# Attention as one stream of units over all pairs of sequences, with a list of steps of its own for each engine

### Which function is being tuned?

```python
def _L0_xattn_ref(x, context, mask, W_q, W_k, W_v, W_o, b_o):   # x is normed, 16 x 224 x 512; context 16 x 750 x 384
    q = (x @ W_q).reshape(b, n, HEADS, DIM_HEAD)                # 8 heads of 64
    k = (context @ W_k).reshape(b, j, HEADS, DIM_HEAD)
    v = (context @ W_v).reshape(b, j, HEADS, DIM_HEAD)
    sim = jnp.einsum('bihd,bjhd->bhij', q, k) * scale
    sim = jnp.where(mask[:, None, None, :], sim, max_neg)
    attn = jax.nn.softmax(sim, axis=-1)
    out = jnp.einsum('bhij,bjhd->bihd', attn, v).reshape(b, n, INNER)
    return out @ W_o + b_o
...
x = x + _L0_xattn_ref(_layernorm(x), ctx_768, mask_BxS2_bk0, ...)
x = x + _L0_ffn_ref(_layernorm(x), L0_ffn_Wr, L0_ffn_W1, L0_ffn_W2)   # router, top 2 of 8 experts
```

### What was edited?

The one list gives way to four: TensorE, ScalarE, VectorE and GpSimd each have a list for the first pair, for a middle pair and for the end. A step name is a kind and a number; unit numbers below zero are units of the pair before. In a middle iteration the units 12 to 15 and the tail (wo, ap, tt, lg, lt) of the pair before are worked among the first units of the pair at hand. fs, fa, fp and fl are the layer norm's steps for the next pair, tl and ap those for the tail, bi the bias, mb the mask, w a chunk of weights, u GpSimd's step of a unit. The tail's transpositions tt now use the two banks psJ of the projections instead of psT; lt, the small transpositions behind lg, is a step of its own. The weights are loaded in the order wk, wq, wv, wo, and the chunks of wv and wo are split within the first pair's iteration. v0 and v1 are made in a pair's own iteration, and no longer ahead of it.

```diff
-PARTS = {"wv": (0, CCH), "wq": (CCH, DCH), "wk": (CCH + DCH, CCH), "wo": (2 * CCH + DCH, DCH)}
+PARTS = {"wk": (0, CCH), "wq": (CCH, DCH), "wv": (CCH + DCH, CCH), "wo": (2 * CCH + DCH, DCH)}
...
-PRO_ORDER = [("fx", 0), ("fx", 1), ("fx", 2), ("fx", 3), ("fc", 0), ("fc", 1), ("fc", 2), ("v", 0), ("v", 1), ("q", 0), ("k", 0)]
-ITER_ORDER = [("v", 2), ("v", 3), ("q", 1), ("k", 1), ("q", 2), ("k", 2), ("q", 3), ("k", 3),
-              ("fx", 0), ("fx", 1), ("fx", 2), ("fx", 3), ("fc", 0), ("fc", 1), ("fc", 2), ("v", 0),
-              ("wo", 0), ("wo", 1), ("wo", 2), ("wo", 3), ("v", 1),
-              ("tt", 0), ("tt", 1), ("q", 0), ("tt", 2), ("tt", 3), ("k", 0), ("lg", 0)]
-SPLIT_AT = {("fc", 0): "wv", ("fc", 2): "wq", ("v", 1): "wk"}
-NPRO, NITER = len(PRO_ORDER), len(ITER_ORDER)
...
+PE_STEPS = order("""
+    t-3 q1 o-4 s0 k1 t-2 o-3 s1 t-1 v0 v1 s2 o-2 t0 s3 o-1 wo0 s4 t1 wo1 k2 o0 t2 s5 v2 o1 wo2 v3
+    s6 q2 t3 wo3 o2 t4 s7 tt0 q3 k3 o3 s8 t5 tt1 s9 fc0 o4 fx0 t6 o5 s10 tt2 tt3 t7
+    s11 o6 fc1 t8 lg0 fx1 s12 o7 lt0 t9 s13 fc2 o8 fx2 t10 s14 o9 fx3 t11 s15 k0 q0 o10 t12 o11
+""")
+ACT_STEPS = order("""
+    q1 t-3 t-2 k1 s0 o-4 o-3 t-1 v0 s1 v1 s2 t0 s3 t1 o-2 o-1 o0 k2 s4 v2 t2 v3 o1 o2 q2 s5 t3 t4
+    s6 q3 k3 t5 s7 fc0 o3 fx0 s8 o4 t6 t7 s9 fc1 o5 t8 o6 s10 s11 fx1 t9 fc2 fx2 s12 o7 o8 fx3
+    s13 o9 t10 t11 k0 o10 s14 q0 t12 s15 o11
+""")
+DVE_STEPS = order("""
+    o-4 t-3 q1 s0 k1 s1 fs0 o-3 t-2 t-1 v0 s2 v1 o-2 s3 fs1 fs2 t0 wo0 fs3 s4 wo1 ap0 fa0 o-1 t1 k2 ap1
+    s5 v2 fp0 t2 fp1 wo2 v3 fp2 ap2 s6 fp3 q2 wo3 o0 o1 tt0 s7 ap3 t3 t4 q3 k3 tt1 s8 t5 fc0 o2 fx0 o3
+    s9 t6 tt2 o4 tt3 t7 s10 fc1 s11 lg0 t8 o5 lt0 fx1 s12 t9 fc2 o6 s13 fx2 s14 o7 fx3 o8
+    s15 o9 t10 t11 k0 t12 q0 o10 o11 mb0
+""")
+POOL_STEPS = order("""
+    u0 u1 u2 tl0 u3 tl1 fl0 u4 tl2 u5 tl3 u6 u7 u8 u9 u10 u11 bi0 bi1 u12 u13 u14 bi2 bi3 u15
+""")
+PE_FIRST = order("""
+    s0 s1 q1 s2 k1 v0 s3 t0 v1 s4 t1 o0 v2 s5 t2 o1 v3 q2 s6 t3 o2 k2 s7 t4 o3 q3 s8 t5 o4 k3
+    s9 t6 fc0 o5 s10 t7 fc1 o6 fx0 s11 t8 o7 fc2 fx1 s12 t9 o8 fx2 s13 t10 o9 fx3 s14 t11 o10 k0 s15 t12 q0 o11
+""")
+ACT_FIRST = order("""
+    s0 w7 s1 w8 q1 w9 s2 k1 v0 t0 s3 v1 t1 s4 o0 w10 v2 t2 s5 o1 w11 v3 q2 t3 s6 o2 w12 k2 t4 s7 o3 w13 q3 t5 s8 o4 k3
+    t6 s9 fc0 o5 t7 s10 fc1 o6 fx0 t8 s11 o7 fc2 fx1 t9 s12 o8 fx2 t10 s13 o9 fx3 t11 s14 o10 k0 t12 s15 q0 o11
+""")
+DVE_FIRST = order("""
+    s0 w7 s1 w8 q1 w9 s2 k1 v0 s3 t0 v1 s4 t1 o0 w10 v2 fs0 s5 t2 o1 w11 v3 fs1 q2 s6 t3 o2 w12 k2 fs2 fs3 s7 t4 fa0 o3 w13 q3
+    s8 t5 o4 k3 s9 t6 fc0 fp0 o5 fp1 s10 t7 fc1 fp2 o6 fp3 fx0 s11 t8 o7 fc2 fx1 s12 t9 o8 fx2 s13 t10 o9 fx3 s14 t11 o10 k0
+    s15 t12 mb0 q0 o11
+""")
+POOL_FIRST = order("u0 u1 u2 u3 u4 u5 u6 u7 fl0 u8 u9 u10 u11 bi0 u12 bi1 u13 bi2 u14 bi3 u15")
+PE_END = order("t-3 o-4 t-2 o-3 wo0 t-1 o-2 wo1 o-1 wo2 tt0 wo3 tt1 tt2 tt3 lg0 lt0")
+ACT_END = order("t-3 o-4 t-2 o-3 t-1 o-2 o-1")
+DVE_END = order("t-3 o-4 t-2 o-3 wo0 t-1 o-2 wo1 o-1 ap0 wo2 ap1 tt0 wo3 ap2 tt1 ap3 tt2 tt3 lg0 lt0")
+RINGED = ("q", "k", "v", "fx", "fc", "wo", "tt", "lg")
 SPLIT = ("fx", "fc", "v", "q", "k")
-HPRO = NPRO
-HITER = sum(k in SPLIT for k, _ in ITER_ORDER)
-LAST_ORDER = ITER_ORDER[:8] + [x for x in ITER_ORDER if x[0] in ("wo", "tt", "lg")]
-NU = 16
-LT = 3
-
-
-FRONT = [("fx", 0), ("fx", 1), ("fx", 2), ("fx", 3), ("fc", 0), ("fc", 1), ("fc", 2)]
-
-
-def steps(nxt):
-
-    out = [("s", 0), ("s", 1), ("v", 2), ("v", 3), ("s", 2)]
-    for u in range(3, NU):
-        if u in (3, 6, 10):
-            hp = {3: 1, 6: 2, 10: 3}[u]
-            out += [("q", hp), ("k", hp)]
-        out.append(("s", u))
-        out.append(("t", u - LT))
-        if u - LT - 1 >= 0:
-            out.append(("o", u - LT - 1))
-        if nxt and u > 10:
-            out.append(FRONT[u - 11])
-    out += [("t", 13), ("o", 12)] + FRONT[5:6] * nxt
-    out += [("t", 14), ("o", 13)] + FRONT[6:7] * nxt
-    out += [("t", 15), ("o", 14), ("o", 15)]
-    out += [("v", 0)] * nxt + [("wo", 0), ("wo", 1), ("wo", 2), ("wo", 3)]
-    out += [("v", 1)] * nxt + [("tt", 0), ("tt", 1)] + [("q", 0)] * nxt + [("tt", 2), ("tt", 3)]
-    out += [("k", 0)] * nxt + [("lg", 0)]
-    return out
-
-
-def split_steps(nxt):
-
-    out = steps(nxt)
-    for n in range(len(out) - 1):
-        if out[n][0] == "s" and out[n + 1][0] == "t":
-            out[n], out[n + 1] = out[n + 1], out[n]
-    return out
+OF_NEXT = order("fx0 fx1 fx2 fx3 fc0 fc1 fc2 q0 k0 fs0 fs1 fs2 fs3 fa0 fp0 fp1 fp2 fp3 mb0 fl0")
+def steps(prev, nxt, first, middle, end):
+    if not prev:
+        return first
+    if nxt is None:
+        return end
+    return middle if nxt else [x for x in middle if x not in OF_NEXT]
...
+PRO_ORDER = order("fc0 fc1 fc2 fx0 fx1 fx2 fx3 k0 q0")
+SPLIT_AT = {("fx", 0): "wk", ("k", 0): "wq"}
...
-        def bank(p, nxt, kind, i):
-
-            if kind == "tt":
-                return psT[i % 2]
-            return psJ[(PRO_ORDER.index((kind, i)) if p is None else order(nxt).index((kind, i)) + NPRO) % 2]
+        def bank(p, prev, nxt, kind, i):
+
+            first = 0 if p is None or not isinstance(p, int) else ring_start(p)
+            return psJ[(first + index(p, prev, nxt, kind, i)) % 2]
...
+            def load_ahead(p):
+
+                sp.wait_ge(proj_mm, ring_start(p) - 2)
+                load_front(sp, T, A, p + 1)
+                sp.wait_ge(mbias, p + 1)
+                load_mask(p + 1)
+
+            def rows_out(p, prev, nxt):
+
+                sp.wait_ge(proj_done, ring(p, prev, nxt, "wo", TP - 1) + 1)
+                sp.dma_start(rows(A["out"][0:NTOK, :], p - 1), xr[:]).then_inc(x2_out, 16)
+                sp.wait_ge(xn2_done, TP * p)
+                sp.dma_start(rows(A["xn2"], p - 1), xn2[:]).then_inc(xn2_out, 16)
+                sp.wait_ge(x2_out, 16 * p)
+                held(sp, passed, xn2_out, 16 * p)
+
+            def load_rows(p):
                 sp.dma_start(xr[:], rows(A["x"], p)).then_inc(xr_in, 16)
...
+                    elif kind == "fl":
                         front_ln(p + 2)
-                for t in range(TP):
-                    rstd(TP * p + t + 1, var2, mv2[:, t, 1:2], rs2[:, t:t + 1], eps2, rs2_done, 1)
+                    elif kind == "tl":
+                        tail_ln(p, i)
+                    else:
+                        if i == 0:
+                            pool.wait_ge(xr_in, 16 * p + 16)
+                        nc.gpsimd.tensor_tensor(xr[:, i, :], xr[:, i, :], T["bias"][:], ALU.add).then_inc(biased, 1)
...
                 elif kind == "wo":
                     if i == 0:
-                        pe.wait_ge(o_lo, NU // 2 * p + NU // 2)
+                        pe.wait_ge(w_lo, WCH)
+                    if i % 2 == 0:
+                        pe.wait_ge(o_lo, NU // 2 * p - 1 + i // 2)
...
-                    pe.wait_ge(xn2_done, TP * p + i + 1)
+                    pe.wait_ge(xn2_done, TP * p - TP + i + 1)
...
+                    elif kind == "lt":
+                        out = bank(p, prev, nxt, "lg", 0)
+                        held(pe, passed, lg_copied, p)
+                        for t in range(TP):
+                            mm = nc.tensor.transpose(out[0:R, TP * R + t * E:TP * R + (t + 1) * E], lgT[:, t * R:(t + 1) * R], ident[0:E, 0:E])
+                        mm.then_inc(lg_t, 1)
...
-                if kind == "v" and i == 0:
+                if kind == "q":
                     pe.wait_ge(zeros, 6)
-                proj(None, True, kind, i, 1)
-            iteration(0, True)
+                proj(None, False, True, kind, i, 1)
+            iteration(0, False, True)
             with pe.Fori(1, NPAIR - 1) as p:
-                iteration(p, True)
-            iteration(NPAIR - 1, False)
+                iteration(p, True, True)
+            iteration(NPAIR - 1, True, False)
+            iteration(NPAIR, True, None)
```

More of the change, by code:

```diff
@@ L188, in split_steps, with order @@
-def split_steps(nxt):
-    out = steps(nxt)
-    for n in range(len(out) - 1):
-        if out[n][0] == "s" and out[n + 1][0] == "t":
-            out[n], out[n + 1] = out[n + 1], out[n]
-    return out
+NU = 16
+def order(text):
+    named = []
+    for word in text.split():
+        kind = word.rstrip("-0123456789")
+        named.append((kind, int(word[len(kind):])))
+    return named
+PE_STEPS = order("""
+    t-3 q1 o-4 s0 k1 t-2 o-3 s1 t-1 v0 v1 s2 o-2 t0 s3 o-1 wo0 s4 t1 wo1 k2 o0 t2 s5 v2 o1 wo2 v3
+    s6 q2 t3 wo3 o2 t4 s7 tt0 q3 k3 o3 s8 t5 tt1 s9 fc0 o4 fx0 t6 o5 s10 tt2 tt3 t7
+    s11 o6 fc1 t8 lg0 fx1 s12 o7 lt0 t9 s13 fc2 o8 fx2 t10 s14 o9 fx3 t11 s15 k0 q0 o10 t12 o11
@@ new lines, in act_steps, with dve_steps, pool_steps, ring_order @@
+def act_steps(prev, nxt):
+    return steps(prev, nxt, ACT_FIRST, ACT_STEPS, ACT_END)
+def dve_steps(prev, nxt):
+    return steps(prev, nxt, DVE_FIRST, DVE_STEPS, DVE_END)
+def pool_steps(prev, nxt):
+    return steps(prev, nxt, POOL_FIRST, POOL_STEPS, [])
+PRO_ORDER = order("fc0 fc1 fc2 fx0 fx1 fx2 fx3 k0 q0")
```

(170 more changed lines are left out.)

125 lines of the change are left out of this document (56 added, 69 removed).

### Where does the old version spend its time?

The page is one execution under the profiler, slowest core; times in us unless marked ns, Lnnn a source line. Parts: engine busy times, 40 slices in busy tenths (PEclk is TensorE's granted clock), DMA queues, the critical chain, the costliest instruction groups (busy, mean ns, idle before and its releaser), DMA issues.

```text
span 2235.4 us, 30763 instructions
## 1 busy us (share of the span) xinstructions
PE 2096.5 (94%) x12038; PEld 1860.0 (83%) x12038; DVE 996.3 (45%) x2223; ACT 678.0 (30%) x1672; POOL 488.8 (22%) x535
## 2 busy tenths in 40 slices
PE   3898998998897699999999999999999999999997
PEld 3777877877875599899989989998998999998997
DVE  4666766666655653422422342242224245234221
ACT  2633634634633222311321131132113124113110
POOL 0643643633633111111010111011111111111100
PEclk9999999999998699999999999999999999999999
DMA  4221121121111332510421251042124225123211
GB/s 131 63 81 50 31 80 44 36 80 38 43 50 57 119 102 64 144 28 19 136 65 15 48 152 36 14 124 70 28 48 137 53 55 154 28 47 115 38 15 15
DMA packets 95528, 148.32 MB, mean 66 GB/s; under 512 B 7920, under 2 KB 49312, under 8 KB 95376
## 3 DMA queue, kind: packets, MB, share of 16 engines
q1 hardware_dynamic: 79632, 109.36, 15.3%
q0 software_dynamic: 15744, 36.71, 9.3%
HBM read 110.66 MB, written 35.39 MB: 65 GB/s over the span
## 4 chain that ended last, share of the span: by engine, by line
PE 65%; DVE 1%; issue 0%; POOL 0%; POOLq 0%; ACT 0%; DVEq 0%
PE psH L1458 31%; PE psY L1458 31%; PE psX L1472 1%; PE psI L1514 1%; DVE w_lo L939 0%; PE psI L1504 0%; POOL out_dram L1274 0%; POOLq L1196 0%; DVE moves L1332 0%; DVE onehot L1340 0%; DVE psH L1410 0%; DVE hT_lo L1436 0%; DVE ys L1380 0%; DVE ys L965 0%; DVE eq_t L1323 0%
## 5 line engine op out<-in xcount | busy, mean ns | idle before, releaser
L1436 DVE SCALAR_TENSOR_TENSOR hT_lo<-psH,hT_hi 128x384 fp32r<-128x384 f32 (+1 forms) x384 | 209.9, 547 | 926.0 <-ACT hT_hi L1299 925.9
L1299 ACT ACTIVATE hT_hi<-psH 128x384 fp32r<-128x384 f32 (+1 forms) x384 | 185.4, 483 | 1112.4 <-PE psH L1458 1112.4
L1458 PE MATMUL psH<-xgT_hi,w_hi 128*128 128x384 f32 (+2 forms) x1536 | 484.3, 315 | 5.6 <-issue 5.4
L1458 PE MATMUL psH<-xgT_hi,w_lo 128*128 128x384 f32 (+2 forms) x1536 | 483.8, 315 | 0.0
L1458 PE MATMUL psH<-xgT_lo,w_hi 128*128 128x384 f32 (+2 forms) x1536 | 482.4, 314 | 0.0
L1458 PE MATMUL psY<-w_hi,hT_hi 128*128 128x512 f32 (+1 forms) x1002 | 403.1, 402 | 0.0
L1458 PE MATMUL psY<-w_lo,hT_hi 128*128 128x512 f32 (+1 forms) x1002 | 394.0, 393 | 0.4 <-issue 0.4
L1458 PE MATMUL psY<-w_hi,hT_lo 128*128 128x512 f32 (+1 forms) x1002 | 394.2, 393 | 0.0
L1458 PEld LDWEIGHTS psH<-xgT_hi,w_hi 128*128 128x128 f32 x1536 | 290.5, 189 | 28.4 <-issue 11.8
L1458 PEld LDWEIGHTS psH<-xgT_lo,w_hi 128*128 128x128 f32 x1536 | 290.6, 189 | 15.4
L1458 PEld LDWEIGHTS psH<-xgT_hi,w_lo 128*128 128x128 f32 x1536 | 290.3, 189 | 0.0
(11 more groups left out here) (188 smaller groups left out, 2939.2 us busy)
## 6 DMA issues: line engine op xcount, KB each, us to landing
stage<-in_L_ffn_W_dram SPq DMA_DIRECT2D x128, 512.0 KB, 4.5
x_sb<-in_x_dram SPq DMA_DIRECT2D x8, 896.0 KB, 7.9
x_res<-in_x_dram SPq DMA_DIRECT2D x8, 896.0 KB, 5.7
out_dram<-x_res SPq DMA_DIRECT2D x8, 896.0 KB, 4.8
xn_rows<-xn SPq DMA_DIRECT2D x8, 896.0 KB, 4.7
c_sb<-in_ctx_dram SPq DMA_DIRECT2D x16, 375.0 KB
out_dram<-zrow SPq DMA_DIRECT2D x9, 256.0 KB, 4.4
xg<-xn_rows,gid POOLq DMA_INDIRECT x72, 3.6
```

The lines of the kernel that those rows point to most:

```text
L1299: nc.scalar.activation(hT[0][:, f % 2, 0:m], psH[f % 2][:, 0:m], ACT.Relu).then_inc(h_hi, 1)
L1436: nc.vector.scalar_tensor_tensor(out=hT[1][:, f % 2, 0:m], in0=psH[f % 2][:, 0:m], scalar=0.0, in1=f32(hT[0][:, f % 2, 0:m]), op0=ALU.max, ...
L1458: mm = nc.tensor.matmul(out, stationary(a, c), moving(b, c), start=first and c == chunks[0] and j == 0, stop=last and c == chunks[-1] and ...
```

### What were the times without the change?

| | |
|---|---|
| median of 3 runs | 2237.76 us (2236.44 to 2246.44) |
| the profiled execution, its own time | 2237.11 us |
| its span in the trace | 2235.4 us |
| mean granted TensorE clock | 0.987 |
| TensorE busy | 2096.5 us (94%) |
| VectorE, ScalarE, GpSimd busy | 996.3, 678.0, 488.8 us |
| psO matmuls, idle before them, released by VectorE's pT_lo | 37.5 us |

### Did it help?

Faster: a run takes 2.2% less time than it did.

| | before | after |
|---|---|---|
| median | 2238.52 us (2236.44 to 2246.44, 4 runs) | 2189.51 us (2186.57 to 2193.01, 4 runs) |
| the profiled execution, its own time | 2237.11 us | 2186.57 us |
| its span in the trace | 2235.4 us | 2184.4 us |
| mean granted TensorE clock | 0.987 | 0.984 |
| first scores matmul | 53.08 us | 46.41 us |

The ratio is 0.9778, with a 95% interval of 0.9764 to 0.9793: 49 us less.

What follows compares the result with a forecast made beforehand. TensorE was taken to bound attention; 55.3 us of waits and 20 us of drain and refill made 75, of which 52 us, plus 3 at the front and 2 at the end, gave 2237.8 - 57 = 2181 us, range 2162 to 2211.

Steps and rivals of the forecast that it cites:

- its waits for VectorE: TensorE in attention: 54 waits for pT_lo (37.5 us) and 25 for x2T, lgT and k_lo (17.8 us); 55.3 us can be covered.
- a stall costs its idle time and 0.25 us of drain and refill: TensorE in attention: beyond idle time, each of 79 stalls costs about 0.25 us, 20 us; together with the waits 75.
- an output product needs the split of the transposition just before it: Attention units: a projection, tail product or other units put between transposition and output product can cover the waits for pT_lo.
- some waits only change place: Attention: each engine works through its list in order, so 0.7 of the 75 us is taken as gain, 52 us.
- The front: Ahead of the first unit: two value projections leave, and the key product can run while zeros are written; 3 us gained.
- The end: Behind the last unit: the first two output projections no longer wait for the last units; 2 us gained.
- The strongest way to the other side: Four lists fit badly: 1.2 us more wait in 128 units, about 154 us, time 2317 us; slower by over 0.5%: 0.05.

### Why was the prediction right in its time and wrong in part of its way?

Forecast were 2181 us, in a range of 2162 to 2211; measured were 2189.5 us, 49 us less than before, where 57 were forecast. That the two are only 8 us apart is in part luck: the middle pairs and the start gave more than was forecast for them, and losses of 16 us that were not in the sum took that away again.

**The main cause.** Each of the six middle pairs takes 74.31 us where it took 84.39, and 6 x 10.08 = 60.5 us is more than the whole gain. TensorE, busy for 81.8 of 90 us before, is now busy for all 90. Two things together do this: units of the next pair are worked beside the last ones of a pair, and ScalarE and VectorE have orders of their own. With the stream over the pairs, TensorE's other steps left ahead of the units and one list for TensorE, ScalarE and VectorE, a pair took 78.33 us and the kernel 2217.2 us: 6.1 of the 10.1 us. (The smaller parts of the change, GpSimd's list and the banks of the tail's transpositions among them, were in that kernel too and were not parted from the stream.) With the changed kernel's own list for TensorE and ScalarE and VectorE following it, a pair took 80.31 us and the kernel 2235.9 us, no clear gain on the kernel before. So TensorE's new list without the other two makes a pair 2.0 us longer than a plain one does, and the two lists take 6.0 us off a pair on top of it. Not tried were each of the two alone, both with the plain list of TensorE, and both with closed pairs.

What the two lists take away is seen in the time for which ScalarE stands ahead of its exponentials for VectorE's maximum. These are its waits in five middle pairs (total, times, longest) of the kernel before, the stream with one list, TensorE's new list followed by the others, and the changed kernel:

```profile
ACT probs L375 <- DVE nmax L477: 73.9, 63, 7.1
ACT probs L488 <- DVE nmax L590: 72.8, 65, 2.2
ACT probs L489 <- DVE nmax L591: 131.0, 75, 3.1
ACT probs L467 <- DVE nmax L569: 6.4, 10, 1.0
```

**That TensorE bounds attention and that its waits for VectorE are what there is to gain: right.** In five middle pairs 37.3 us of waits in 56 stalls became none.

**That a stall costs its idle time and 0.25 us of drain and refill: it fits for the whole.** Before, a pair had 37.3 / 5 = 7.46 us of idle time in 11.2 stalls and now has none; if all the rest is put down to the stalls, it is (10.08 - 7.46) / 11.2 = 0.23 us for each. The stream with one list is less close: 11.0 us of waits in 20 stalls of five pairs, and 4.0 us more for a pair than the changed kernel, which leaves 0.45 us for each.

**That an output product needs the split of the transposition just before it, so that steps put between the two cover the wait: the step that failed.** The product needs the split of the transposition one unit earlier, in the kernel before as in the changed one. These are TensorE's transpositions, ScalarE's high parts and VectorE's work ahead of the output product that starts at 237.51 us, behind 0.35 us of waiting for pT_lo, in the kernel before:

```profile
234.85 0.59 PE L632 MATMUL psT<-ident,probs 112*125 112x112 f32 x4
...
236.58 0.59 PE L632 MATMUL psT<-ident,probs 112*125 112x112 f32 x4
```

```profile
235.47 0.54 ACT L381 ACTIVATE pT_hi<-psT 125x448 fp32r<-125x448 f32 x1 [0.53 <-PE psT L632]
...
237.35 0.52 ACT L381 ACTIVATE pT_hi<-psT 125x448 fp32r<-125x448 f32 x1
```

```profile
235.91 0.41 DVE L477 CUSTOM_DVE_ANT_0 probs<-psS,mask_bias 112x250 f32<-112x250 f32 x1
...
236.25 0.69 DVE L427 BATCH_NORM_STATS2 st<-x_sb 112x6 f32<-112x512 f32 x1
236.85 0.61 DVE L490 TENSOR_TENSOR pT_lo<-psT,pT_hi 125x448 fp32r<-125x448 f32 x1
```

The low part at 236.85 us is that of the transposition at 234.85: the high part of the later one is written only from 237.35 us on. It was late because VectorE had a later unit's maximum and a statistic of the layer norm ahead of it, not because TensorE had left too little between. At the stall at 268.2 us VectorE had stood 1.04 us for ScalarE's copy of the next x before it came to the low part, and ScalarE then 0.93 us for VectorE's maximum. Only the product of a pair's last unit stands close behind its own transposition. So what had to change was the order on the helping engines and the work beside a pair's last units. With closed pairs and other steps moved between transposition and product the kernel took 2239.5 us, ratio 0.9995 (0.9985 to 1.0004). The wait for pT_lo fell from 25.8 to 13.9 us in five pairs, but all waits together only from 37.3 to 36.0: the output projection, which a value projection no longer stood ahead of, waited 4.4 us for oT_lo, and the moved steps 4.9 us for banks and for the context's low part. ScalarE and VectorE had the same steps moved, since one list sets all three; a move on TensorE alone was not tried.

**That some waits only change place, so that 0.7 of 75 us comes back: mis-sized for the middle pairs.** By idle time and 0.25 us a stall, six middle pairs have 6 x (7.46 + 11.2 x 0.25) = 61.6 us of the 75, and 60.5 came back. The losses lay elsewhere: 9.9 us in the first and last pairs, 6.3 us behind attention, neither of which was in the sum. From the first scores matmul to the end of attention 50.6 us were gained (675.6 to 625.0) where 54 were forecast, 52 for the waits and 2 for the end; that this is close comes of the loss in the outer pairs.

**The first pair.** In the changed kernel TensorE stands 7.05 us for the next pair's layer norm. VectorE's list of the first pair has the last two of its four steps behind the low part of the context transposition fc1. ScalarE's copy of that comes after exponentials, which wait 2.47 us for VectorE. From 84 to 104 us the granted clock is 0.74, 84 matmuls against 144 in the kernel before. With the four steps earlier in that list the wait was gone, but attention became only 4.0 us shorter and the median 2 us (2187.6 us; against the kernel before on the same chip 54 us less, with intervals that overlap): other waits, 1.9 us for pT_lo and 1.3 us for a bank, lay just behind it. How the rest of the 9.9 us divides was not measured. A part of it is work that changed sides: the value projections v0 and v1 stood ahead of the first unit (40.0 to 47.0 us, fourteen of the eighteen matmuls at the durations of the half clock, mostly 0.63 us, and the last four at 0.40) and are now done in the first pair.

**The front: forecast 3 us, measured 6.7** up to the first scores matmul, of which those two projections, 18 matmuls, are by estimate some 18 x 0.235 = 4.2 us at the full clock that come back in the first pair (0.235 us is the spacing of the last ones). The net 2.5 us fit. Whether the key product ahead of the zeros has a part in it was not parted.

**The end: forecast 2 us; it fits.** From the last transposition of probabilities to the last copy of logits it takes 25.4 us (638.07 to 663.45) against 28.3 (692.44 to 720.72).

**Behind attention, where nothing was changed: forecast 0, measured 6.3 us lost.** The timeline of TensorE in the first expert of the changed kernel:

```profile
707.27 0.28 PE L1551 MATMUL psH<-xgT_lo,w_hi 128*128 128x256 f32 x1
709.63 0.28 PE L1551 MATMUL psH<-xgT_hi,w_lo 128*128 128x256 f32 x1 [2.08 <-issue]
...
711.33 0.63 PE L1551 MATMUL psY<-w_lo,hT_hi 128*128 128x512 f32 x1
...
715.05 0.40 PE L1551 MATMUL psY<-w_lo,hT_hi 128*128 128x512 f32 x1
```

TensorE stands 2.08 us between two matmuls of one product, released by nothing that the timeline shows, and the matmuls behind it run at half the clock for three more microseconds (0.63 us against 0.40). Another such wait, of 3.0 us, stands at 882 us. From the first matmul behind attention on, such waits come to 9.3 us, and to 5.8 in the kernel before; the difference of 3.5 us, 0.8 us for w_lo and the half clock make up most of the 6.3. This is no accident of one trace: the five kernels with the stream took 1513.0 to 1520.6 us from the first matmul behind attention to the end, with 2.1 to 2.4 us at the first of these places and 3.0 to 4.2 at the second; the three with closed pairs took 1506.1 to 1508.1 us, with at most 0.6 us at either.

The DMA queues point at what ends these waits. Queue q8, which the page lists as "instruction", starts a packet at 707.4 us and one at 882.8, and TensorE goes on 2.2 and 2.4 us later; in the kernel before the packets at 761.5 and 764.7 us are followed by TensorE going on at 764.05 and 767.04, after waits of only 0.96 and 0.37 us. This fits a TensorE that stands there for its instructions to be loaded; the traces do not name the engine that a packet is for, and no run tried it. Why the packets come later against TensorE's work with the stream stays open. The Trainium skill says in "Runtime: NRT & Kernel Launch", section "Instruction fetch mechanics", that a taken branch whose target lies outside the fetched pages makes an engine stand until they are there. The packets of q8 agree with a load at these places; whether a branch calls for them no run here shows.

**The strongest way to the other side was a real one.** Lists that fit badly were to cost up to 154 us. In VectorE's list each low part was put ahead of the maximum of the unit next to it, the order that ScalarE has, which looked like the better one. That made the kernel with closed pairs 66 us slower (2306.3 us) and the stream 32.6 us slower. VectorE then waited 0.97 us for ScalarE's high part and ScalarE 1.36 us for VectorE's maximum, in one unit after the other. A step that is ready stands behind one that is not: with the changed kernel's list of TensorE followed by ScalarE and VectorE, a context transposition that was in PSUM by 262.7 us was copied by ScalarE only at 266.63 us, behind an exponential that had waited 1.36 us. The Trainium skill says in "PSUM — Partial Sum Buffer", section "Engine vs sequencer instructions", that the queues of ScalarE, VectorE and GpSimd are strictly first in, first out; for ScalarE this trace agrees.

### What carries over to other kernels?

When an engine's waits are spread over many small ones at the consumers of a chain through two other engines, look first at which step of the chain each wait is for, and at what the helping engine did ahead of it; then at the order of all three lists together. Filling the one list between producer and consumer gave nothing (84.39 us for a pair before and after), letting the next block's units run into the end of this one gave 6.1 us, and orders of their own for ScalarE and VectorE, with a new one for TensorE, the other 4.0. In the list of a helping engine put first what is ready, above all what frees a bank, and check for each neighbouring pair of steps whether the two helpers would then wait for one another in turn; a single turn cost 7.8 us for a pair, a part of it by a lower clock. The first and last blocks need care of their own: a single wait of 7 us there took the clock down with it, and mending it uncovered other waits, so that only 4 us came of it.

### What was not expected of the hardware?

A wait of 7.05 us of TensorE in the first pair brought the granted clock down to its half level, 1.2 GHz; in windows of 4 us it was 0.76, 0.50, 0.50 and 0.96 from 90 to 106 us, so some of the work behind the wait ran at 1.2 GHz. In the first expert shorter waits came ahead of the same: behind one of 0.75 us, 0.9 us of matmuls and one of 2.08 us the clock was 0.74 from 708 to 712 us and 0.84 over the next 4 us. In the kernel before the waits at these places were 0.96 and 0.37 us, and the clock stayed at 1.00 from 764 to 780 us. The same expert code took 5 to 14 us longer behind the attention stages with the stream than behind those with closed pairs. The long waits in it end 2.2 and 2.4 us after a packet of the instruction queue starts; why these packets come at other moments stays open.
